# Attention with a gated feed-forward: batches written out, weighted values moved within a slot, one load moved within a batch

## What was changed

On all five engines the loop over batches 1 to 14 becomes a Python loop, so that each batch is written out as its own instructions. On TensorE the weighted values of a slot are issued after the third score instead of after the second, and the second maxima of a slot, which came right after the third score, now come after the weighted values. In slots with a turn, the turn now comes after the second score and the weighted values behind the third. The load of the second chunk's rows of a batch moves from the fourth half step of the batch to its top, ahead of everything else that the DMA-issuing engine does in the batch.

```diff
             def batch(b, first, last):
+                if not first:
+                    load_xn(b, 1)
                 for g in range(GROUPS):
...
                             sp.dma_start(x_b[:], x_v[b]).then_inc(residual_in, 16)
-                        if hs == HALVES + 1 and not first:
-                            load_xn(b, 1)
                         if hs == HALF_STEPS // 2 and not last:
                             load_xn(b + 1, 0)
...
-            with nc.Fori(1, batches - 1, engines=(sp.engine,), hint_back_edge=True) as b:
+            for b in range(1, batches - 1):
                 batch(b, False, False)
...
                             at += 1
+                        if j == 2 and (s >= LAG or not first):
+                            weighted_values(b, s - LAG)
                         if j in (0, second) and has_maxima(hs, last):
                             maxima.max_scores(pe, (g + 1) % GROUPS, half, 2 * kt + (j > 0), base + at, at)
                             at += 1
                         if j == 1:
-                            if s >= LAG or not first:
-                                weighted_values(b, s - LAG)
                             for name in turns(hs, kt, first, last):
...
-                with nc.Fori(1, batches - 1, engines=(pe.engine,), hint_back_edge=True) as b:
+                for b in range(1, batches - 1):
                     batch(b, False, False, large)
```

More of the change, by code:

```diff
@@ L985, in _ @@
             batch(0, True)
-            with nc.Fori(1, batches, engines=(act.engine,), hint_back_edge=True) as b:
+            for b in range(1, batches):
                 batch(b, False)
@@ L1033, in _ @@
             batch(0, True, False)
-            with nc.Fori(1, batches - 1, engines=(dve.engine,), hint_back_edge=True) as b:
+            for b in range(1, batches - 1):
                 batch(b, False, False)
@@ L1129, in _ @@
             batch(0, True, False)
-            with nc.Fori(1, batches - 1, engines=(pool.engine,), hint_back_edge=True) as b:
+            for b in range(1, batches - 1):
                 batch(b, False, False)
```

## The computation

```python
xn = _layernorm(x, axis=-1)
# attention: q of 16 heads, k and v of 4 groups, each repeated for 4 heads
scores = jnp.einsum('bqhd,bkhd->bhqk', q, k) * SCALE
weights = jax.nn.softmax(scores, axis=-1)
s = jnp.einsum('bhqk,bkhd->bqhd', weights, v).reshape(B, T, 256) @ Wo
# feed-forward
h = _silu(xn @ wg.T) * (xn @ wu.T)
g = _silu(h @ wd.T)
out = x + s * g
```

## The kernel as it stood

| | before |
|---|---|
| time, median of 3 (lowest to highest) | 3750.11 us (3747.97 to 3758.25) |
| the profiled execution's own time | 3756.8 us |
| its span | 3755.0 us |
| TensorE matmul busy | 3340.9 us (89%) |
| VectorE busy | 2739.9 us (73%) |
| ScalarE busy | 2679.3 us (71%) |
| GpSimd busy | 1732.8 us (46%) |
| granted TensorE clock, mean | 0.942 |

### One profiled run, no edit

The page is one execution under the profiler, slowest core; times in us unless marked ns, Lnnn a source line. Parts: engine busy times, 40 slices in busy tenths (PEclk is TensorE's granted clock), DMA queues, the critical chain, the costliest instruction groups (busy, mean ns, idle before and its releaser), DMA issues.

```text
span 3755.0 us, 73630 instructions
## 1 busy us (share of the span) xinstructions
PE 3340.9 (89%) x20867; PEld 1014.7 (27%) x20867; DVE 2739.9 (73%) x2995; ACT 2679.3 (71%) x5281; POOL 1732.8 (46%) x1517
## 2 busy tenths in 40 slices
PE   8968998989899898989899898989989898998987
PEld 4522222222222222222222222222222222222222
DVE  7778886767677776767777676778767676876761
ACT  4527877777687777768686776768777676877775
POOL 2213636354453735445363544536363454526354
PEclk9979999999999999999999999999999998999998
DMA  8951121121112121221211122111121211112111
GB/s 269 284 153 41 47 63 56 50 63 56 58 44 75 38 59 54 59 60 46 68 47 50 54 59 65 47 61 47 53 65 47 67 52 53 52 54 59 48 37 44
DMA packets 294598, 253.91 MB, mean 68 GB/s; under 512 B 126592, under 2 KB 246656, under 8 KB 294272
## 3 DMA queue, kind: packets, MB, share of 16 engines
q1 hardware_dynamic: 294272, 249.56, 22.6%
HBM read 155.06 MB, written 93.32 MB: 66 GB/s over the span
## 4 chain that ended last, share of the span: by engine, by line
PE 47%; issue 23%; POOL 10%; ACT 5%; DVE 3%; DMA 2%; SPq 2%; ACTq 1%; POOLq 0%; DVEq 0%
PE psum L867 15%; PE psum L830 12%; PE psum L823 12%; PE psum L133 6%; ACT probs L976 3%; DVE minus_max L162 3%; PE psum L877 2%; POOL y_b L1055 2%; POOL h_high L1087 1%; POOL gate_tanh L1083 1%; POOL up_part L1080 1%; POOL h_t L1087 1%; POOL h_low L1089 1%; DMA q_stack<-max_parts 1%; ACT o_sum L946 1%
## 5 line engine op out<-in xcount | busy, mean ns | idle before, releaser
L162 DVE TENSOR_REDUCE minus_max<-psum 128x1 f32<-128x1024 f32 x2048 | 2430.5, 1220 | 795.1 <-PE psum L133 787.7
L976 ACT ACTIVATE probs<-psum 128x512 f32<-128x512 f32 x4096 | 2173.0, 610 | 537.6 <-PE psum L823 470.1
L823 PE MATMUL psum<-q_stack,k_stack 50*128 50x512 f16 x4096 | 1270.9, 391 | 317.4 <-ACT gate_half L958 214.5
L133 PE MATMUL psum<-k_stack,q_stack 48*128 48x512 f16 x4096 | 1104.1, 392 | 29.1 <-DVE minus_max L162 16.6
L867 PE MATMUL psum<-probs,v_ones 128*32 128x512 f32 x8192 | 1113.4, 616 | 10.1 <-ACT o_sum L946 2.1
L823 PEld LDWEIGHTS psum<-q_stack,k_stack 50*128 50x128 f16 x4096 | 289.2, 94 | 1552.6 <-ACT probs L976 1026.1
L1080 POOL TENSOR_TENSOR up_part<-up_part,gate_half 128x512 f32<-128x512 f32 x192 | 243.9, 1270 | 397.4 <-ACT up_part L961 396.2
L1095 POOL TENSOR_TENSOR sum_tanh<-sum_tanh,sum_half 128x256 f32<-128x256 f32 x128 | 93.8, 733 | 474.1 <-ACT sum_half L967 474.1
L830 PE MATMUL psum<-rows_high,w_half 128*128 128x512 f16 x768 | 308.8, 402 | 3.8 <-ACT probs L976 0.4
L830 PE MATMUL psum<-rows_low,w_half 128*128 128x512 f16 x768 | 306.1, 399 | 0.0
L957 ACT ACTIVATE gate_tanh<-psum 128x512 f32<-128x512 f32 x192 | 114.6, 597 | 263.9 <-POOL h_low L1089 221.2
(11 more groups left out here) (76 smaller groups left out, 2037.1 us busy)
## 6 DMA issues: line engine op xcount, KB each, us to landing
q_stack<-q_parts SPq DMA_DIRECT2D x768, 64.0 KB, 2.4
outputs<-o_sum SPq DMA_DIRECT2D x128, 256.0 KB, 2.1
x_t<-x SPq DMA_DIRECT2D x32, 512.0 KB, 5.1
xn_rows<-xn_t SPq DMA_DIRECT2D x32, 512.0 KB, 3.2
q_parts<-parts SPq DMA_DIRECT2D x64, 256.0 KB, 3.3
rows_t<-xn_rows SPq DMA_DIRECT2D x32, 512.0 KB, 4.8
x_b<-x SPq DMA_DIRECT2D x16, 1024.0 KB, 8.1
o_b<-outputs SPq DMA_DIRECT2D x64, 256.0 KB
```

Of the source, the lines that this page charges most:

```text
L133: ins = pe.matmul(self.psum[:, self.ring_bank(at) + tile], self.q_stack[rows, g, half, j, queries], self.k_stack[rows, g, tile * BANK:(til ...
L162: self.nc.vector.tensor_reduce(self.minus_max[:, half, unit:unit + 1], self.psum[:, bank:bank + 2].rearrange("p a n -> p (a n)"), AX.X, AL ...
L823: pe.matmul(psum[:, score_use(0, s, j) % S_BANKS], maxima.k_stack[rows, g, kt * P:(kt + 1) * P], maxima.q_stack[rows, g, half, HEAD_AT[j]] ...
L976: nc.scalar.activation(probs[:, kt % NR, j], psum[:, score_use(0, s, j) % S_BANKS], ACT.Exp, scale=SCORE_SCALE).then_inc(s_read, 1)
```

## Expected

It took two TensorE stops per batch and the order of work within a slot to decide: 3750 us, less 325 for the stops, plus 425 for the order, made 3850 us, range 3650 to 3940.

## Timing with the edit

Slower: a run takes 4.2% more time than it did.

| | before | after |
|---|---|---|
| time, median (lowest to highest) | 3751.57 us (3747.97 to 3758.25) | 3909.97 us (3907.07 to 3915.88) |
| ratio, 95% interval | | 1.0422 (1.0401 to 1.0443) |
| mean granted TensorE clock of the profiled run | 0.942 | 0.982 |
| instructions | 73630 | 57709 |

The account below looks back on a forecast made before the run.

Parts of the forecast that it names:

- the early load ends the stop at the second chunk: Second chunk's rows, asked for at the top of a batch, arrive in time: about 14.2 us in 15 batches, 213 us.
- writing out the batches saves the loop edges: Batches written out lose TensorE's stop at the loop edge: 3.3 us 14 times, 46 us, besides slow matmuls after it.
- the third score would wait until ScalarE had read the piece in its bank: TensorE's slots after pieces: third score and everything behind it wait, 1.0 us after 12 gate pieces, 0.5 after 20 others.
- only the fourth score would come later: Slots elsewhere: fourth score 0.2 us later on the loop through ScalarE, 32 times per batch.
- some of the order's cost would be absorbed: Whole kernel: the order costs 28 us per batch, at most 450 us in 16, of which 425 is counted.
- The two mis-sized terms of the order: Per batch: 1.0 us after 12 gate pieces and 0.5 after 20 others; elsewhere fourth score 0.2 us later, 32 times.
- the savings: TensorE's two stops per batch: 213 us for rows, 46 for loop edges, 67 for slow matmuls, about 325 us off.
- the sign: Whole kernel becomes slower, chance 0.66; same 0.06, faster 0.28.

## Afterwards

### Why the prediction was right, and where its terms were off

The main cause of the slowdown is the place of the weighted values on TensorE. With the order of before put back, and everything else of the change kept, the kernel took 3404 us instead of 3910: the order costs 506 us and eats the 353 us that the other two parts give. Most of this comes from TensorE's queue, where weighted values, which could run, now stand behind a score or a turn that waits (246 us behind pieces, 158 us in slots with a turn).

- That the early load ends the stop at the second chunk: right, in mechanism and size. The prediction took 14.2 us in 15 batches plus 2.3 us each of slow matmuls, 248 us; alone in the kernel before, the early load gave 248.5 us. GpSimd's 295.6 us of waits for the rows fell to 2.8 in the changed kernel.
- That writing out the batches saves the loop edges: right, but undersized. Predicted were 3.3 us of wait and 2.3 of slow matmuls at 14 edges, 78 us; measured, as the difference of the kernel with the early load alone (3508 us) and the one also written out (3404 us), 104 us, 7.5 us per edge. In the traces of these two the first slot of a batch took 7.25 and 3.05 us (medians), 59 us in all, and the second slot gave 14 us. Another 15 us lie before the first score of the ninth slot, where TensorE waited 17.9 us in all for the DMA of the maxima with the loops and 2.5 us without them; the prediction had no term for this wait.
- That the third score would wait until ScalarE had read the piece in its bank, and all behind it with it: right. Releasing the gate piece's bank one activation earlier, with TensorE's order unchanged, took 81 us off the changed kernel. Sized too high, though: predicted were 1.0 us behind 12 gate pieces and 0.5 behind 20 others, 352 us in 16 batches; in the traces the slots there grew by 246 us, 0.60 and 0.41 us each. In one slot behind a gate piece weighted values began 1.56 us after the first score, with the order of before put back 0.54 us after it: 1.02 us later, as forecast. So part of such a delay was absorbed, and where is not shown. Behind gate pieces at least 77 of 116 us are the wait, as the early release shows. The other 39 us, 0.20 us per slot, are of the size of a score that used to run beside the maxima, but the lost overlap was not tried by itself, and some wait was left with the early release too.
- That in the 32 slots of a batch behind no piece only the fourth score would come later, on the loop through ScalarE, 0.2 us each and 102 us in all: this is the step that failed. Those slots cost 259 us. 12 of the 32 hold a turn (a transpose or projection that needs a bank VectorE must empty), and these grew by 158 us, 0.82 each. Moving weighted values back had also moved the turn in front of them, where its wait is no longer hidden; the prediction left that out. With the turns put behind weighted values again the changed kernel took 144 us less (3766 us). About 15 of the 158 us are TensorE's clock: in or right behind 12 of the 30 slots with two turns it fell to 0.50, and these slots took 0.7 to 1.2 us more than the others of their kind; with the turns put back it fell in no batch. The 20 slots without a turn cost 102 us, where the prediction's 0.2 us makes 64. The two with no piece or turn in them or just ahead grew from 2.39 to 2.61 us as forecast, but the ten that carry a piece themselves, away from turns, grew by 0.4 to 0.65 us each, and no run shows why.
- That some of the order's cost would be absorbed (425 us counted of 450): wrong in sum, 506 us came through. Behind pieces 106 us less came through than was estimated, elsewhere 157 more; the slots account for all of it.

The two mis-sized terms of the order, 106 us too much behind pieces and 157 too little elsewhere, partly cancelled, and the savings came out larger as well (353 us against 325), so that the total of 3850 us was only 60 us low although the order cost 506 us and not 425. This is luck in the split, not in the sign.

The 2.61 us can be read off ScalarE in the changed kernel, from the fourth score of one slot to the fourth score of the next, with no turn and no piece between them (start us, us, idle time before in brackets):

```profile
1135.86 2.07 ACT L976 ACTIVATE probs<-psum 128x512 f32<-128x512 f32 x4 [0.54 <-PE psum L823]
...
1138.47 0.60 ACT L976 ACTIVATE probs<-psum 128x512 f32<-128x512 f32 x1 [0.54 <-PE psum L823]
```

From one start to the next are 2.61 us, 2.07 of work and 0.54 idle, where it idled 0.33 us before. The loop: the third score waits for the exponential of the fourth score of the slot before; weighted values (1.0 us) and the maxima (0.23 us) follow it before the next fourth score can be made. Before, the maxima were not on that loop.

### What to carry to other kernels

An in-order queue pays for a wait with all the work behind it. So put the long product that waits for nothing ahead of the instruction that waits: here 1.06 us of weighted values hid the read of a PSUM bank in one kind of slot and a reduction in another, and moving them behind one more score exposed both. When work is moved past an instruction, list everything whose place relative to it changes (here also the turns), and price the kinds of slots one by one. And a change in parts needs a run for each part: here 353 us of gain lay under a loss of 506.

### What the runs showed of the hardware

After a stop TensorE's clock costs time once more. Four windows of the kernel before, around a stop at the second chunk (window in us, its length, then busy time and instructions of TensorE, its weight loads, VectorE, ScalarE and GpSimd; then granted clock, DMA share, GB/s):

```profile
1200.00:1214.50 14.50, 14.35 (x99) 3.75 (x101) 12.35 (x12) 12.52 (x25) 0.00 (x0) 1.00 0.46 145
1215.50:1229.70 14.20, 0.00 (x0) 0.00 (x0) 0.24 (x1) 1.06 (x3) 11.90 (x10) 0.62 0.07 29
1229.80:1235.50 5.70, 5.70 (x22) 1.06 (x24) 2.45 (x2) 3.51 (x7) 5.46 (x6) 0.50 0.02 4
1237.00:1250.00 13.00, 12.90 (x91) 4.48 (x91) 9.90 (x11) 11.08 (x23) 5.67 (x6) 1.00 0.25 68
```

TensorE idled 14.2 us and then worked at a granted clock of 0.50 (1.2 GHz), in the window of 5.7 us and, by shorter windows, until 1236.00 us; it had 2.4 GHz again 6.2 us or a little more after the work began. By estimate, half of that time, some 3 us, was lost. The Trainium skill, "TensorE: Matmul & The Clock Gate", section "What's actually happening", says that the throttled state is the default and activity releases it; the rows agree.

Short waits close together were at times followed by the same. In the changed kernel single waits in the batches stay at 1.1 us or less, and the granted clock is 0.99 over two batches (1000 to 1460 us). But in a slot with two turns TensorE waited 0.53 us before the transpose at 1012.73 us and 0.85 us before the projection at 1013.86, and then (same columns as above):

```profile
1008.00:1014.90 6.90, 5.42 (x36) 1.54 (x28) 5.08 (x6) 4.39 (x9) 0.00 (x0) 1.00 0.20 48
1015.00:1018.30 3.30, 3.30 (x15) 0.65 (x16) 0.42 (x1) 0.93 (x2) 0.00 (x0) 0.50 0.49 122
```

The changed kernel's batches have 12 such stretches at 0.50, in or right behind 12 of the 30 slots with two turns. With the turns behind weighted values its batches have none.

A loop edge cost ScalarE about 4 us. In the kernel before, across an edge:

```profile
1116.31 0.38 ACT L967 ACTIVATE sum_half<-psum 128x256 f32<-128x256 f32 x1
1120.65 2.06 ACT L976 ACTIVATE probs<-psum 128x512 f32<-128x512 f32 x4 [3.96 <-issue]
```

In 14 such idle times, which end in nothing that the profile shows as a releaser, ScalarE lost 55.2 us; written out, none of them is left. Instructions were on the move meanwhile. Among the DMA packets of the idle time above (1116.69 to 1120.65 us; queue and kind: packets, MB, share of 16 engines) is:

```profile
q14 instruction: 1, 0.01, 0.6%
```

In each of the 14 idle times there is one such packet, of 8 KB, and in each a packet of 16 KB on another instruction queue began at most about 1 us before. Here the smaller one ended at 1119.04 us, 1.6 us before ScalarE went on. The Trainium skill, "Runtime: NRT & Kernel Launch", section "Instruction fetch mechanics", says that a taken branch to a page which isn't at hand must wait for its fetch by DMA. That the idle time went when the branches went, and that instructions were moved during it, agrees; that ScalarE waited for just these packets, no row here shows.
